# A mixture of sixteen experts in a decoder kernel: expert-sorted blocks of 128 token rows in place of all experts for all tokens

### Which function is being tuned?

```python
def _L2_ffn_ref(hidden_states, router_w, w_gate, w_up, w_down, sh_gate, sh_up, sh_down, sh_gate_w):
    E, K = (16, 4)
    I_MOE, I_SH = (176, 704)
    logits = h @ router_w.T
    probs = jax.nn.softmax(logits.astype(jnp.float32), axis=-1)
    top_vals, top_idx = jax.lax.top_k(probs, K)
    top_vals = top_vals / jnp.maximum(top_vals.sum(-1, keepdims=True), 1e-09)
    comb = jnp.zeros((N, E), h.dtype).at[jnp.arange(N)[:, None], top_idx].add(top_vals)
    g = jnp.einsum('nh,ehi->eni', h, w_gate)
    u = jnp.einsum('nh,ehi->eni', h, w_up)
    y = jnp.einsum('eni,eih->enh', jax.nn.silu(g) * u, w_down)
    routed = jnp.einsum('enh,ne->nh', y, comb)
    shared = jax.nn.silu(h @ sh_gate) * (h @ sh_up) @ sh_down
    sg = jax.nn.sigmoid(h @ sh_gate_w)
    return (routed + sg * shared).reshape(orig)
```

### What was edited?

The shared expert keeps its six chunks, five ahead of the routed part and one behind it. The routed experts no longer run for all tokens. Each token row, with its 16 ranks behind it, is scattered four times to DRAM by GpSimd (32 indirect DMAs of 128 rows) into a store that is sorted by expert and padded to whole blocks of 128 rows, 47 of them at most, which are all run. For each block the rows and the weights of its expert are fetched, with the expert's number read into a register; the rows are transposed, go through up, silu, product and down, and are scattered to their place in a second store (47 indirect DMAs). At the end the four outputs of every token are read back and added with their gates on VectorE. The rings of rows, weights and outputs have four slots each.

```diff
-NI2 = -(-(E2 * I2 + ISH) // P)
-assert E2 * I2 % P == 0
+TOP2 = 4
+NSH = -(-ISH // P)
+REST = I2 - P
+NBLK = E2 - 1 + TOP2 * B * T // P
+ROWW = D + E2
+SPARE_ROW = TOP2 * B * T
+W2N = 3 * KD * P + 2 * D
...
         for i in range(RING2):
-            sp.dma_start(W2[:, i, :], w2f[E2 * I2 // P + i]).then_inc(S[f"w_slot{i}"], 16)
+            sp.dma_start(W2[:, i, :], w2s[i]).then_inc(S[f"w_slot{i}"], 16)
+        sp.wait_ge(S["nothing"], 1)
+        sp.dma_start(sorted_rows.rearrange("(b p) c -> p b c", p=P),
+                     NOTHING[:].rearrange("p (b c) -> p b c", b=1).to_broadcast([P, NBLK, ROWW])).then_inc(S["rows_clear"], 16)
...
+                    def up_weights(b, e):
+                        sp.dma_start(WE[:, b % RINGE, 0:UP], w2e[bass.ds(e, 1), :, 0:UP].rearrange("a p n -> p (a n)")
+                                     ).then_inc(S[f"up_slot{b % RINGE}"], 16)
+
+                    def down_weights(b, e):
+                        j = b % RINGE
+                        own = w2e[bass.ds(e, 1)]
+                        sp.dma_start(WE[:, j, UP:UP + D], own[:, :, UP:UP + D].rearrange("a p n -> p (a n)")
+                                     ).then_inc(S[f"down_slot{j}"], 16)
+                        sp.dma_start(WE[0:P // 2, j, UP + D:W2N], own[:, 0:P // 2, UP + D:W2N].rearrange("a p n -> p (a n)")
+                                     ).then_inc(S[f"down_slot{j}"], 16)
+
+                    def rows(b):
+                        sp.dma_start(XB[:, b % RINGE, :], sorted_rows[b * P:(b + 1) * P, :]).then_inc(S[f"rows{b % RINGE}"], 16)
...
-                    def gates(i):
-                        n = i - shared
-                        if n >= RINGG:
-                            sp.wait_ge(S["pool_mark"], d["pool_mark"] + NCH * (i - RINGG + 1))
-                        owner = [(order[i] * P + r) // I2 for r in range(P)]
-                        cut = next((r for r in range(P) if owner[r] != owner[0]), P // 2)
-                        for lo, hi in ((0, cut), (cut, P)):
-                            e = owner[lo]
-                            sp.dma_start(GR[lo:hi, n % RINGG, :], gate_rows[e:e + 1, :].to_broadcast([hi - lo, B * T])
-                                         ).then_inc(S[f"g_slot{n % RINGG}"], 16)
-
-                    for i in range(RING2, NI2):
-                        weights(i)
-                        if i == shared:
-                            sp.wait_ge(S["gates_copied"], d["gates_copied"] + 1)
-                            sp.dma_start(gate_rows[0:E2, :], GT[0:E2, :]).then_inc(S["gates_sent"], 16)
-                            sp.wait_ge(S["gates_sent"], d["gates_sent"] + 16)
-                        if i >= shared:
-                            gates(i)
+                        sp.dma_start(W2[:, i % RING2, :], w2s[i]).then_inc(S[f"w_slot{i % RING2}"], 16)
+                    sp.wait_ge(S["blocks"], d["blocks"] + 1)
+                    sp.wait_ge(S["blank"], d["blank"] + 1)
+                    for b in range(RINGE):
+                        e = sp.value_load(EXPERT[0:1, b:b + 1], min_val=0, max_val=E2 - 1)
+                        up_weights(b, e)
+                        down_weights(b, e)
+                    sp.wait_ge(S["rows_sent"], d["rows_sent"] + 16 * TT * TOP2)
+                    for b in range(RINGE):
+                        rows(b)
+                    for b in range(RINGE, NBLK):
+                        sp.wait_ge(S["turned"], d["turned"] + b - RINGE + 1)
+                        sp.wait_ge(S["row_of"], d["row_of"] + b - RINGE + 1)
+                        rows(b)
+                        e = sp.value_load(EXPERT[0:1, b:b + 1], min_val=0, max_val=E2 - 1)
+                        sp.wait_ge(S["up_ps"], d["up_ps"] + routed(b - RINGE))
+                        up_weights(b, e)
+                        sp.wait_ge(S["down_ps"], d["down_ps"] + routed(b - RINGE))
+                        down_weights(b, e)
+                    for j in range(RINGE):
+                        sp.wait_ge(S[f"out_slot{j}"], d[f"out_slot{j}"] + 16 * len(range(j, NBLK, RINGE)))
+                    for g in range(TT // 2):
+                        for k in range(TOP2):
+                            at = k * B * T + 2 * g * P
+                            sp.dma_start(spare[k][:, 2 * g:2 * g + 2, :], chosen[at:at + 2 * P, :].rearrange("(t p) n -> p t n", p=P)
+                                         ).then_inc(S[f"rows{g}"], 16)
...
                     def go_down(i, c):
-                        pe.wait_ge(S["pool_mark"], d["pool_mark"] + NCH * i + c + 1)
+                        pe.wait_ge(S["mult_out"], d["mult_out"] + units(i, c))
+                        if i == FRONT:
+                            pe.wait_ge(S["evacuated"], d["evacuated"] + NBLK)
                         for j in range(TPC):
                             t = c * TPC + j
-                            last = pe.matmul(PS[:, 4 + t // 2, (t % 2) * D:(t % 2 + 1) * D], HO[:, c, j * P:(j + 1) * P],
-                                             chunk(i, 2), start=i == 0 and t % 2 == 0, stop=i == NI2 - 1,
+                            last = pe.matmul(PS[:, 4 + t // 2, (t % 2) * D:(t % 2 + 1) * D], MO[:, c, j * P:(j + 1) * P],
+                                             chunk(i, 2), start=i in (0, FRONT) and t % 2 == 0, stop=i in (FRONT - 1, NSH - 1),
                                              skip_group_check=True)
+                        last.then_inc(S["down_ps"], 1)
+
+                    def count(pe):
+                        pe.wait_ge(S["chosen_mask"], d["chosen_mask"] + 1)
+                        m = MASK[:].rearrange("p t e -> p (t e)")
+                        pe.matmul(PS[:, 0, 0:TT * E2], lower[:], m, start=True, stop=False, skip_group_check=True)
+                        for t in range(1, TT):
+                            pe.matmul(PS[:, 0, t * E2:TT * E2], ones[:], m[:, 0:(TT - t) * E2], start=False, stop=t == TT - 1,
+                                      skip_group_check=True)
+                        for t in range(TT):
+                            last = pe.matmul(PS[:, 1, 0:E2], ones[:], m[:, t * E2:(t + 1) * E2], start=t == 0, stop=t == TT - 1)
+                        last.then_inc(S["counts"], 1)
...
+                    def turn(b):
+                        pe.wait_ge(S[f"rows{b % RINGE}"], d[f"rows{b % RINGE}"] + 16 * (b // RINGE + 1))
+                        if b >= 2:
+                            pe.wait_ge(S["ht"], d["ht"] + b - 1)
+                        for k in range(KD):
+                            last = pe.transpose(turn_bank(b)[:, k * P:(k + 1) * P], XB[:, b % RINGE, k * P:(k + 1) * P], ident)
+                        last.then_inc(S["turned"], 1)
+
+                    def expert_up(b):
+                        pe.wait_ge(S["ht"], d["ht"] + b + 1)
+                        pe.wait_ge(S[f"up_slot{b % RINGE}"], d[f"up_slot{b % RINGE}"] + 16 * (b // RINGE + 1))
+                        if b >= 2:
+                            pe.wait_ge(S["mult_out"], d["mult_out"] + routed(b - 2))
+                        for i in range(3):
+                            for k in range(KD):
+                                last = pe.matmul(up_bank(b)[:, i * P:(i + 1) * P], WE[:, b % RINGE, (i * KD + k) * P:(i * KD + k + 1) * P],
+                                                 XT[:, b % 2, k * P:(k + 1) * P], start=k == 0, stop=k == KD - 1)
+                        last.then_inc(S["up_ps"], 1)
+
+                    def expert_down(b):
+                        pe.wait_ge(S[f"down_slot{b % RINGE}"], d[f"down_slot{b % RINGE}"] + 32 * (b // RINGE + 1))
+                        pe.wait_ge(S["mult_out"], d["mult_out"] + routed(b))
+                        if b >= 2:
+                            pe.wait_ge(S["evacuated"], d["evacuated"] + b - 1)
+                        else:
+                            pe.wait_ge(S["x_added"], d["x_added"] + TT)
+                        for k in range(2):
+                            last = pe.matmul(down_bank(b), HD[:, b % 2, k * P:(k + 1) * P], WE[:, b % RINGE, UP + k * D:UP + (k + 1) * D],
+                                             start=k == 0, stop=k == 1)
                         last.then_inc(S["down_ps"], 1)
...
-                    for i in range(NI2):
+                    for i in range(FRONT):
                         for c in range(NCH):
-                            if i == TURN and c == 0:
-
-                                pe.wait_ge(S["gates"], d["gates"] + 1)
-                                pe.wait_ge(S["mult_out"], d["mult_out"] + NCH * i + 1)
-                                for t in range(TT):
-                                    last = pe.transpose(PS[0:E2, t // 4, (t % 4) * P:(t % 4 + 1) * P], G[:, t, :], ident)
-                                last.then_inc(S["turned"], 1)
+                            if i == COUNT_AT and c == 0:
+                                pe.wait_ge(S["mult_out"], d["mult_out"] + units(i, 0))
+                                count(pe)
```

(183 more changed lines are left out.)

156 lines of the change are left out of this document (113 added, 43 removed).

### What does the profiler show before the change?

The page is one execution under the profiler, slowest core; times in us unless marked ns, Lnnn a source line. Parts: engine busy times, 40 slices in busy tenths (PEclk is TensorE's granted clock), DMA queues, the critical chain, the costliest instruction groups (busy, mean ns, idle before and its releaser), DMA issues. The chain is left out here.

```text
span 1352.7 us, 23648 instructions
## 1 busy us (share of the span) xinstructions
PE 1227.5 (91%) x9359; PEld 739.4 (55%) x9374; DVE 769.2 (57%) x2069; ACT 554.3 (41%) x1096; POOL 334.2 (25%) x376
## 2 busy tenths in 40 slices
PE   5878897969998998999998999999999999996898
PEld 3456543658654444566664545555555555663455
DVE  6733586585785346678866745242111126778955
ACT  4777054643354243644444544111111115446453
POOL 2454012000022000445541312232222223451100
PEclk9988998979999999999999998999999999997899
DMA  9000000000220300000000000223322300000000
GB/s 373 0 2 1 1 2 1 0 1 0 117 88 1 125 0 1 1 3 2 3 2 1 2 1 12 68 66 96 95 82 85 106 17 1 2 2 0 0 1 31
DMA packets 13341, 47.24 MB, mean 35 GB/s; under 512 B 1688, under 2 KB 4888, under 8 KB 12464
## 3 DMA queue, kind: packets, MB, share of 16 engines
q1 hardware_dynamic: 13232, 45.74, 10.0%
HBM read 44.59 MB, written 1.15 MB: 34 GB/s over the span
## 5 line engine op out<-in xcount | busy, mean ns | idle before, releaser
L827 ACT ACTIVATE PT<-PS 128x384 f32<-128x384 f32 (+1 forms) x320 | 153.2, 531 | 185.7 <-PE PS L640 138.3
L2007 PE MATMUL PS<-HT,WA 128*128 128x512 f32 x448 | 201.6, 593 | 2.4 <-DVE MO L2085 2.0
L2085 DVE TENSOR_TENSOR MO<-PS,AO 128x512 f32<-128x512 f32 x56 | 38.7, 691 | 205.9 <-ACT AO L2075 205.8
L2075 ACT ACTIVATE AO<-PS 128x512 f32<-128x512 f32 x56 | 33.3, 597 | 247.9 <-PE PS L2007 247.8
L2007 PEld LDWEIGHTS PS<-HT,WA 128*128 128x128 f32 x448 | 84.6, 190 | 87.7 <-issue 82.9
L760 DVE CUSTOM_DVE_ANT_0 junk<-PS,TRI 128x128 bf16<-128x128 f32 (+1 forms) x384 | 112.6, 353 | 4.0 <-PE PS L621 0.2
L241 PE MATMUL PS<-identb 128*128 128x512 bf16 x420 | 105.2, 390 | 4.9 <-PEq L593 1.8
L2015 PE MATMUL PS<-WA,HO 128*128 128x256 f32 x448 | 105.5, 378 | 0.0
L2015 PEld LDWEIGHTS PS<-WA,HO 128*128 128x128 f32 x448 | 84.5, 189 | 34.7 <-issue 24.9
L2140 POOL TENSOR_TENSOR HO<-MO,GR 128x512 f32<-128x512 f32 x44 | 57.8, 1314 | 168.6 <-PE PS L2015 168.6
L621 PE MATMUL PS<-KS,QM 32*128 32x128 f32 (+1 forms) x768 | 86.7, 347 | 7.5 <-DVE QM L794 6.6
(11 more groups left out here) (323 smaller groups left out, 2398.1 us busy)
## 6 DMA issues: line engine op xcount, KB each, us to landing
WA<-w2f_in SPq DMA_DIRECT2D x28, 384.0 KB, 4.3
WA<-wl_in SPq DMA_DIRECT2D x1, 5137.0 KB, 15.3
GR<-gate_rows SPq DMA_DIRECT2D x20, 256.0 KB, 3.8
GB<-gate_rows SPq DMA_DIRECT2D x8, 512.0 KB, 7.0
WB<-wb_in SPq DMA_DIRECT2D x1, 3208.0 KB, 19.2
WA<-wa_in SPq DMA_DIRECT2D x1, 2560.0 KB, 14.7
WA<-wa_in SPq DMA_DIRECT2D x1, 1792.0 KB, 15.5
GR<-gate_rows SPq DMA_DIRECT2D x4, 448.0 KB, 3.9
```

The costliest lines, as they stand in the source:

```text
L827: act.activation(PT[:, g % 3, st_slot(k), 0:W], PS[:, st_bank(g, k), 0:W], ACT.Exp, scale=scale).then_inc(S["at_exp"], 1)
L2007: last = pe.matmul(PS[:, 2 * c + half, :], chunk(i, half)[:, k * P:(k + 1) * P], HT[:, k, c * CH:(c + 1) * CH], start=k == 0, stop=k == KD ...
L2085: dve.tensor_tensor(MO[:, c], PS[:, 2 * c + 1, :], AO[:, c], ALU.mult).then_inc(S["mult_out"], 1)
```

### How fast was the old version?

| | |
|---|---|
| time, median of three runs | 1354.63 us (1352.70 to 1359.07) |
| the profiled execution: its own time, and its span | 1354.48 us, 1352.7 us |
| TensorE (matmul) busy | 1227.5 us, 91% of the span |
| VectorE, ScalarE, GpSimd busy | 769.2, 554.3, 334.2 us |
| mean granted TensorE clock | 0.963 of full speed |
| the mixture's matmuls, first to last | from 805.8 to about 1105 us of the span |
| TensorE busy from 836 to 1090 us | 254.00 of 254.00 us |

### Did it help?

Change in run time: -3.7%.

The changed kernel takes 1304.49 us (median of four runs, 1304.22 to 1310.13) against 1356.76 us for the kernel before on the same chip (four runs, 1352.70 to 1359.07). The ratio is 0.9628, 95% interval 0.9590 to 0.9666: faster by 52 us, where 18 us were forecast. The profiled execution took 1310.13 us, span 1308.4 us.

The account below looks back on a forecast made before the run. TensorE was taken to bound the mixture: its matmuls fall from 289 to 236 us (62 shared, 174 for 47 blocks), 53 less; 35 us added and exposed leave 18 saved, about 1337 us, range 1290 to 1398.

Parts of the forecast that it names:

- the bound: Mixture stage: TensorE sets the pace, 5.16 us per half-chunk, 289 us for 28 chunks, with the other engines hidden behind it.
- the direction: Whole kernel: faster, by 18 us; chance of faster by over 0.5% 0.58, slower by over 0.5% 0.34.
- the exposed parts: Around the blocks: 6 us routing work, 17 us TensorE waiting for the 32 scatters, 12 us at the end, together 35.
- the price of a block: TensorE's transposes, up and down products of one block: 3.1 to 4.4 us, taken as 3.7, so 174 us for 47.
- the dearer price of a 128-column product: TensorE, in a block's price: 0.43 us per 128-column product, from the dearer of two profile rows.
- the cheaper price: TensorE, in a block's price: 0.27 us per 128-column product, from 4.3 us for 32 rows, two to a matmul.
- the near rivals: Block loop: SyncE's four transfers 2.2 us plus register read, DMA queue 2.9 us a block, both below 3.7; no chance given.
- The feared way to be slower: Block loop: GpSimd or SyncE paces at about 4.8 us a block, about 1404 us; slower by over 0.5% had chance 0.34.

### Why the saving came out at 52 us and not at 18

**The main cause.** The kernel is faster because TensorE set the pace of the stage and the change takes half of its routed work away. Before, 22 routed chunks for all 1024 tokens cost 22 x 10.32 = 227 us. After, 47 blocks of 128 rows cost TensorE 2.42 us each, 114 us, measured where weights were fetched for four blocks only and TensorE was busy 117.2 of 117.5 us. Waits for rows above all, and a start at a granted clock of 0.56, give back about 32 us of that: the blocks take 145.3 us. Another 31 us are exposed outside them. What is left is 50.8 us by the two traces and 52 us by the times.

**Right: the bound, and the direction.** TensorE set the pace before, at 5.16 us for one chunk and half of the tokens, and the shared chunks kept that price: in the changed kernel successive down products of the shared chunks start 5.17 us apart (863.78 and 868.95 us).

**Right in their sum: the exposed parts.** Forecast were 6 us for the routing, 17 for the scatters and 12 for the end, 35 together; 31 were measured. The routing costs nothing: the front takes 67.7 us, of which five chunks are 51.6, and the 16.1 left are what was there before (305.4 us, less 289.0 for 28 chunks and 0.3 from the last down product at 1110.9 to the first addition at 1111.2). The wait for the scatters is 16.5 us: 32 of them, mostly 1.27 us apart, run from 850.7 to 892 us, while the shared chunks end at 879.5. The end costs 14.5 us: 25.1 from the last block at 1041.3 to the first addition at 1066.4, less 10.3 for the last chunk and the 0.3 that the end took before. What sets its length are the additions: VectorE waits 2.3 us for the first outputs, until 1051.8, and then adds without a gap until 1066.1, while TensorE is done with the last chunk at 1051.6.

**Wrong: the price of a block.** The prediction priced a block's two transposes, six 128-column and two 256-column products at 3.1 to 4.4 us of TensorE. The step that failed is "I take 3.7, so 47 blocks are 174 us". They took 145.3 us, 29 us less, and that is nearly the whole miss of 34; TensorE's own work is 2.42 us a block. That the blocks run at 3.09 us, the lower end of the forecast, is chance: this pace is not TensorE's.

Three readings failed in that price. First, the dearer price of a 128-column product, 0.43 us, was a row's 27.7 us over half of its 128 records, at two to a product. But line 683 of the kernel before, where that row comes from, is a transpose of one record each, run two at a time, so that it is 0.22 us and no price of a product. Second, the cheaper price, 0.27, divides a group's busy time by its products, and this also holds the tail of the last matmul of each short run, which in the loop overlaps the next group: in the changed kernel busy time over count gives 72.5/282 = 0.257 us for an up product. With the six up products of each block done twice, a further product cost 63 us / 282 = 0.223 us. A 512-column product takes 0.86 us (four of them from 865.51 to 868.95 us in the changed kernel), and a quarter of that is 0.215, so fresh weights cost next to nothing. The Trainium skill, in "TensorE: Matmul & The Clock Gate", section "Step-by-step: what each phase is for", says that the next tile's weights load while this tile's matmul runs; the trace agrees, with weight loads of 0.196 us each recorded beside products whose rows start 0.112 us apart. Third, a transpose was counted as a product of two rows; it is one row, and the two of a block cost 0.21 us in place of the 0.54 to 0.86 that the range assumed.

**Half right: the near rivals.** The prediction said that SyncE and the DMA engines come near the pace but stay below it. By TensorE's true 2.42 us they do not. The blocks run at 3.09 us, and SyncE holds them there: four transfers and a register read take it 2.92 us per block, and its waits for TensorE 0.17. The prediction had the four transfers right at 2.2 us and gave the register read no figure; it takes about 0.8. The DMA engines, priced at 2.9 us a block, carried the same transfers at 2.54 us a block when asked early enough.

Behind SyncE stands a second limit, the request for a block's token rows, sent less than two blocks ahead of their use; the rows landed 3.9 us after it in this kernel's loop, and 4.1 and 4.7 us in two of the variants (medians). In this table lifting one of them alone brought 3 us at most, lifting both 26 us:

| what was changed | blocks, us | per block | kernel, us |
|---|---|---|---|
| nothing | 145.3 | 3.09 | 1304.5 |
| rows asked for by ScalarE, SyncE relieved | 145.8 | 3.10 | 1306.0 |
| rows asked for four blocks earlier, by SyncE | 142.1 | 3.02 | 1301.7 |
| both of these | 119.6 | 2.54 | 1280.8 |

In the second row ScalarE asks for the rows with 3.3 us of TensorE's own work left before their use, so the limit there is that of its own order. With the rows still asked for by SyncE, one weight transfer per block in place of three, with 8% more bytes, gave 131.4 us and 1295.2 us: SyncE is relieved, and the second limit then stands at 2.80 us a block or lower. The Trainium skill, in "DMA: Bandwidth & Descriptors", section "Issuing engines are not separate DMA queues", says that issuing from several engines saves only the sequencer's time, usually small beside the transfer. Here that time set the pace, 2.92 us of SyncE per block against 2.42 us of TensorE: giving a quarter of the transfers to ScalarE was worth nothing by itself and 22 us (142.1 against 119.6) once the rows were asked for early enough.

**The feared way to be slower** was 4.8 us a block on GpSimd or SyncE. GpSimd's scatters take 1.04 us per block and SyncE 2.92, so it was far off. The two errors in the miss point in opposite directions: TensorE was overpriced by 1.3 us a block, and the pace of SyncE was underpriced, so that the sum missed by only 0.6.

Part of the landing time goes with the weights: where they were fetched for four blocks only, rows landed after 2.1 us (median) in place of 3.9. Not settled: what limits the one-transfer kernel at 2.80 us. That kernel with an eight-slot ring wasn't tried.

### What carries over to other kernels?

Price a short matmul by the distance between starts inside a run, not by busy time over count, which adds the tail once per run, and look in the code whether the row that gives a price is the operation that it shall price. When work is cut from the engine that sets the pace, work out the next pace-setters to the same precision: the issuing engine's time per iteration with register reads, and the lead of each request in iterations against its landing time under load. When taking away one suspected limit changes nothing, look for a second one behind it, and for what else the edit has moved, before the first is acquitted.

### What did the runs show of the hardware that was not expected?

- At the full granted clock a float32 product of 128 columns with fresh 128 x 128 weights costs 0.223 us, a 512-column one 0.86 us; a float32 transpose of 128 x 128 costs about half a product, 0.11 us.
- An indirect DMA of 128 rows occupies GpSimd for about 1 us, and 32 in a row mostly start 1.27 us apart. In the block loops its rows landed 4.0 to 5.6 us after the request in variants that fetch weights for every block, and 2.4 us where they were fetched for four blocks only (medians).
- SyncE mostly took 0.33 to 0.55 us per transfer and about 0.8 us around a register read; at 2.92 us per block it was full.
- The DMA engines carried these transfers, of about 1.5 KB a packet, at 247 GB/s in the changed kernel and at 301 GB/s when requests came early and from two engines (327 GB/s from 900 to 1000 us, where the queues filled 99% of them).
